# First expert layer of an audio tower: shared convolution as a TensorE loop, experts chosen in the router stage, ranks formed ahead of it

### What is the reference?

```python
def _L0_ffn_ref(x, rc_w1, rc_b1, rc_w2, rc_b2, sh_w1, sh_b1, sh_w2, sh_b2, e_w1, e_b1, e_w2, e_b2, ln_g, ln_b):
    ...
    rc = conv1d_same(xt, rc_w1, rc_b1)                      # router: 3 taps
    rc = jax.nn.gelu(rc, approximate=False)
    rc = conv1d_same(rc, rc_w2, rc_b2)                      # 3 taps, 10 experts
    logits = jnp.transpose(rc, (0, 2, 1)).reshape(-1, E)
    vals, idx = jax.lax.top_k(logits, K)                    # K = 2
    gv = jax.nn.softmax(vals, axis=-1)
    ...
    h = jax.nn.elu(jnp.einsum('nd,edh->enh', x2, e_w1) + e_b1[:, None, :])
    eo = jnp.einsum('enh,ehd->end', h, e_w2) + e_b2[:, None, :]
    y = jnp.einsum('end,ne->nd', eo, gates).reshape(B, T, d)
    sh = conv1d_same(xt, sh_w1, sh_b1)                      # shared path: 9 taps, 128 -> 512
    sh = jax.nn.silu(sh)
    sh = conv1d_same(sh, sh_w2, sh_b2)                      # 1 tap, 512 -> 128
    z = residual + y + jnp.transpose(sh, (0, 2, 1))
    ...                                                     # layer norm
```

### What was edited?

- The router stage picks the two experts (`max`, `max_index`) piece by piece, where the logits arise; `best` and `at` are handed on in place of the logits.
- The sorting constants are fetched ahead of the first convolution weights.
- VectorE forms the one-hots first, then splits piece 0 and the weights, then does the slots and the table, and only then the gates and the splits of pieces 1 to 3.
- TensorE ranks first, transposes the tokens second, waits for `table_ready` (the counts now lie in the bank of the first projection), and runs the convolution as a loop over batch entries: both halves, then both projections. The second half of it is the same loop, started after `yo_ready` as well as `hid_ready`.
- `h_done` and `y_done` start at 4 and 2, so that all waits of the loop are on positive values.
- GpSimd's gathers wait until the convolution of unit 4, the first one behind the expert blocks, is done (`h_full` at 20).

```diff
-            with dve.Fori(0, B) as b:
+            for b in range(B):
+                tiles = range(b * TILES, (b + 1) * TILES)
                 dve.wait_ge(l_done, b + 1)
-                nc.vector.tensor_tensor(lg[:, bass.ds(b * TILES, TILES), :], l_ps[:],
+                nc.vector.tensor_tensor(lg[:, b * TILES:(b + 1) * TILES, :], l_ps[:],
                                         b2[:, :].unsqueeze(1).to_broadcast([P, TILES, E0]), ALU.add).then_inc(lg_ready, 1)
-            dve.wait_ge(lg_ready, B + 1)
-
-
-def sorted_experts(nc, io, K, lg, y, xs, ys):
+                dve.wait_ge(lg_ready, b + 2)
+                for t in tiles:
+                    nc.vector.max(best[:, t, :], lg[:, t, :]).then_inc(best_ready, 1)
+                dve.wait_ge(best_ready, (b + 1) * TILES)
+                for t in tiles:
+                    nc.vector.max_index(at[:, t, :], best[:, t, :], lg[:, t, :]).then_inc(found, 1)
+            dve.wait_ge(found, TOK_TILES)
+
+
+def sorted_experts(nc, io, K, best, at, y, xs, ys):
 
     zT = K["zT"]
-    E, NB, UNITS, FIRST_UNITS = E0, NB0, 2 * B, 4
+    E, NB, UNITS, FIRST_B = E0, NB0, 2 * B, 2
+    FIRST_UNITS = 2 * FIRST_B
...
-            sp.dma_start(w1[0][:], io["sh_w1"][:, 0, :]).then_inc(w1_in[0], 16)
             sp.dma_start(sort_c[:], io["sort0"]).then_inc(consts_in, 16)
             sp.dma_start(lower_in[:], io["sort_lower"]).then_inc(consts_in, 16)
-            for k in range(1, TAPS_S):
+            for k in range(TAPS_S):
                 if k >= 3:
                     sp.wait_ge(w_split, k - 2)
                 sp.dma_start(w1[k % 3][:], io["sh_w1"][:, k, :]).then_inc(w1_in[k % 3], 16)
...
+            pool.wait_ge(h_full, FIRST_UNITS * HJ + HJ)
...
-            for n in range(TOK_TILES // 4):
-                if n >= 2:
-                    pe.wait_ge(z_tok_ready, n - 1)
-                for i in range(4):
-                    b, t = divmod(n * 4 + i, TILES)
-                    at_col = LEAD + b * LP + t * P
-                    mm = nc.tensor.transpose(tr[n % 2][:, i * P:(i + 1) * P], zT[:, at_col:at_col + P], K["ident"][:])
-                mm.then_inc(z_full, 1)
-
-            def conv(u):
-                b, i = divmod(u, 2)
+            def conv(b, i):
                 if i == 0:
                     pe.wait_ge(z_split, b + 1)
-                if u == FIRST_UNITS:
-                    pe.wait_ge(hid_ready, 2 * NB)
                 for j in range(HJ):
-                    if u >= 1:
-                        pe.wait_ge(h_done, (u - 1) * HJ + j + 1)
+                    pe.wait_ge(h_done, b * (2 * HJ) + (i * HJ + j + 1))
                     for k in range(TAPS_S):
-                        if u == 0 and j == 0:
+                        if i == 0 and j == 0:
                             pe.wait_ge(w_split, k + 1)
                         js = slice(j * P, (j + 1) * P)
-                        start = b * LP + i * HALF + LEAD + k - TAPS_S // 2
+                        start = i * HALF + LEAD + k - TAPS_S // 2
                         mm = three_passes(nc, hb[j][:, 0:HALF + 1], (w1h[:, k, js], w1l[:, k, js]),
-                                          [part[:, start:start + HALF + 1] for part in z_parts],
+                                          [part[:, bass.ds(b * LP + start, HALF + 1)] for part in z_parts],
                                           start=(k == 0), stop=(k == TAPS_S - 1))
                     mm.then_inc(h_full, 1)
 
-            def project(u):
-                if u == 0:
-                    pe.wait_ge(w_in, 48)
-                pe.wait_ge(h_done, (u + 1) * HJ)
-                if FIRST_UNITS <= u < FIRST_UNITS + 2:
-                    pe.wait_ge(yo_ready, NB)
-                if u >= 2:
-                    pe.wait_ge(y_done, u - 1)
+            def project(b, i):
+                pe.wait_ge(h_done, b * (2 * HJ) + (i * HJ + 2 * HJ))
+                pe.wait_ge(y_done, b * 2 + (i + 1))
                 for j in range(HJ):
-                    mm = nc.tensor.matmul(ob[u % 2][:, 0:HALF], w2[:, j, :], hid[u % 2][:, j, :],
+                    mm = nc.tensor.matmul(ob[i][:, 0:HALF], w2[:, j, :], hid[i][:, j, :],
                                           start=(j == 0), stop=(j == HJ - 1))
                 mm.then_inc(o_full, 1)
 
+            def convolve(b0, b1):
+                with pe.Fori(b0, b1) as b:
+                    conv(b, 0)
+                    conv(b, 1)
+                    project(b, 0)
+                    project(b, 1)
+
             def rank():
                 pe.wait_ge(both_ready, 1)
-                pe.wait_ge(z_tok_ready, TOK_TILES // 4)
-                counts = tr[0][:, 0:(TOK_TILES + 1) * E].rearrange("p (t e) -> p t e", e=E)
+                counts = ob[0][:, 0:(TOK_TILES + 1) * E].rearrange("p (t e) -> p t e", e=E)
...
-            conv(0)
             rank()
-            for u in range(1, FIRST_UNITS):
-                conv(u)
-                project(u - 1)
-            project(FIRST_UNITS - 1)
-            pe.wait_ge(y_done, FIRST_UNITS)
+            for n in range(TOK_TILES // 4):
+                if n >= 2:
+                    pe.wait_ge(z_tok_ready, n - 1)
+                for i in range(4):
+                    b, t = divmod(n * 4 + i, TILES)
+                    at_col = LEAD + b * LP + t * P
+                    mm = nc.tensor.transpose(tr[n % 2][:, i * P:(i + 1) * P], zT[:, at_col:at_col + P], K["ident"][:])
+                mm.then_inc(z_full, 1)
+            pe.wait_ge(w_in, 48)
+            pe.wait_ge(table_ready, 1)
+            convolve(0, FIRST_B)
+            pe.wait_ge(y_done, 2 * FIRST_B + 2)
...
-            for u in range(FIRST_UNITS, UNITS):
-                conv(u)
-                if u > FIRST_UNITS:
-                    project(u - 1)
-            project(UNITS - 1)
+            pe.wait_ge(hid_ready, 2 * NB)
+            pe.wait_ge(yo_ready, NB)
+            convolve(FIRST_B, B)
...
+            act.sem_inc(h_done, HJ)
...
+            dve.sem_inc(y_done, 2)
...
-            split_rows(0)
-            dve.wait_ge(z_split, 1)
-            for k in range(TAPS_S):
-                dve.wait_ge(w1_in[k % 3], 16 * (k // 3 + 1))
-                if k > 0:
-                    dve.wait_ge(w_split, k)
-                split(w1[k % 3][:], masked[:, 0:HID], w1h[:, k, :], w1l[:, k, :], w_split)
-
-            for t in range(TOK_TILES):
-                nc.vector.max(best[:, t, :], lg[:, t, :]).then_inc(best_ready, 1)
-            dve.wait_ge(best_ready, TOK_TILES)
-            for t in range(TOK_TILES):
-                nc.vector.max_index(at[:, t, :], best[:, t, :], lg[:, t, :]).then_inc(found, 1)
-            dve.wait_ge(found, TOK_TILES)
             nc.vector.tensor_tensor(g[:, 0, :].unsqueeze(2), best[:, :, 1:2], best[:, :, 0:1], ALU.subtract).then_inc(diff_ready, 1)
...
             c.link(nc.vector.memset(both[:, TOK_TILES, :], 0.0))
             nc.vector.tensor_tensor(both[:, 0:TOK_TILES, :], one[:, 0, :, :], one[:, 1, :, :], ALU.add).then_inc(both_ready, 1)
-            dve.wait_ge(exp_ready, 1)
-            c.link(nc.vector.tensor_scalar(ge[:, 1, :], ge[:, 0, :], 1.0, None, ALU.add))
-            c.link(nc.vector.reciprocal(g[:, 0, :], ge[:, 1, :]))
-            c.link(nc.vector.tensor_tensor(g[:, 1, :], g[:, 0, :], ge[:, 0, :], ALU.mult))
-
-            for b in range(1, B):
-                split_rows(b)
+            split_rows(0)
+            dve.wait_ge(z_split, 1)
+            for k in range(TAPS_S):
+                dve.wait_ge(w1_in[k % 3], 16 * (k // 3 + 1))
+                if k > 0:
+                    dve.wait_ge(w_split, k)
+                split(w1[k % 3][:], masked[:, 0:HID], w1h[:, k, :], w1l[:, k, :], w_split)
 
             dve.wait_ge(ranked, 1)
-            counts = tr[0][:, 0:(TOK_TILES + 1) * E].rearrange("p (t e) -> p t e", e=E)
+            counts = ob[0][:, 0:(TOK_TILES + 1) * E].rearrange("p (t e) -> p t e", e=E)
             c.link(nc.vector.tensor_copy(taken[:], counts[:, TOK_TILES, :]))
...
             nc.vector.tensor_copy(table[:], owner[:]).then_inc(table_ready, 1)
 
+            dve.wait_ge(exp_ready, 1)
+            c.link(nc.vector.tensor_scalar(ge[:, 1, :], ge[:, 0, :], 1.0, None, ALU.add))
+            c.link(nc.vector.reciprocal(g[:, 0, :], ge[:, 1, :]))
+            c.link(nc.vector.tensor_tensor(g[:, 1, :], g[:, 0, :], ge[:, 0, :], ALU.mult))
+
+            for b in range(1, B):
+                split_rows(b)
+
```

More of the change, by code:

```diff
@@ L1300, with conv_router @@
 ZERO_ROWS = 11
-def conv_router(nc, io, K, lg, xs):
+def conv_router(nc, io, K, best, at, xs):
     zT = K["zT"]
@@ L1312, in conv_router @@
         rc = a.sb("rc", [P, 1 + LP + 1])
+        lg = a.sb("lg", [P, TOK_TILES, E0])
         zeros = a.sb("zeros", [P, ZERO_ROWS * P])
@@ L1315, in conv_router @@
         l_ps = a.ps("l_ps", [P, TILES, E0])
-        w_in, filled, zeroed, xs_zero, conv_done, rc_done, l_done, lg_ready = (a.sem(n) for n in (
```

(22 more changed lines are left out.)

### What does the profiler show before the change?

How to read it: one execution, slowest core, us unless ns; L and a number is a source line. 1 busy time by engine, 2 the same in 40 slices (tenths; PEclk the granted TensorE clock), 3 DMA queues, 4 the chain that set the end, 5 groups by cost and what they waited for, 6 DMA issues and landing times. The chain is left out here.

```text
span 3432.5 us, 46388 instructions
## 1 busy us (share of the span) xinstructions
PE 2927.0 (85%) x15629; PEld 1888.1 (55%) x15629; DVE 1765.8 (51%) x3628; ACT 1350.9 (39%) x2746; POOL 116.9 (3%) x152
## 2 busy tenths in 40 slices
PE   5399999998599996758886899999499999949997
PEld 3144444444388893424444456665366666637775
DVE  3366565565244605441343577766377767542223
ACT  2155555554213412224222355554155555524443
POOL 0000000000032050000000000000100000000000
PEclk8589999999689997868766899999699999968998
DMA  2344444443124510001000313120232332101110
GB/s 89 103 137 137 137 137 135 134 134 105 71 85 132 187 39 4 0 0 43 7 0 5 137 67 134 67 94 40 68 92 64 81 71 67 29 5 75 73 49 23
DMA packets 151160, 262.32 MB, mean 76 GB/s; under 512 B 44316, under 2 KB 114844, under 8 KB 146508
## 3 DMA queue, kind: packets, MB, share of 16 engines
q1 hardware_dynamic: 140580, 244.65, 22.7%
q10 hardware_dynamic: 7360, 9.44, 0.9%
q0 software_dynamic: 3072, 6.30, 0.6%
HBM read 153.80 MB, written 69.35 MB: 65 GB/s over the span
## 5 line engine op out<-in xcount | busy, mean ns | idle before, releaser
L2536 ACT ACTIVATE lstm_gate<-lstm_g_ps,lstm_bias 128x373 f32<-128x373 f32 x368 | 209.8, 573 | 250.8 <-PE lstm_g_ps L2497 235.6
L927 DVE TENSOR_REDUCE rel_nmax<-rel_s_ps 128x1 f32<-128x746 f32 x192 | 179.2, 933 | 195.4 <-PE rel_s_ps L784 150.9
L3135 DVE TENSOR_REDUCE caus_nmx<-caus_a_ps 128x4 f32<-128x512 f32 (+5 forms) x352 | 215.9, 642 | 106.0 <-PE caus_a_ps L2951 103.3
L891 ACT ACTIVATE rel_probs<-rel_s_ps,rel_nmax 128x746 f32<-128x746 f32 x192 | 169.6, 883 | 253.1 <-DVE rel_nmax L927 150.4
L2497 PE MATMUL lstm_g_ps<-lstm_state,lstm_w 128*128 128x373 f32 x640 | 254.2, 479 | 6.7 <-DVE lstm_state L2619 4.1
L3086 ACT ACTIVATE caus_probsT<-caus_s_ps 128x512 f32<-128x512 f32 (+4 forms) x352 | 189.7, 558 | 149.6 <-PE caus_s_ps L2970 145.9
L2491 PE MATMUL lstm_g_ps<-lstm_xm,lstm_w 128*128 128x373 f32 x512 | 202.3, 477 | 0.0
L1237 ACT ACTIVATE moe_hid<-moe_h_ps,moe_w 128x373 f32<-128x373 f32 x256 | 135.4, 572 | 144.7 <-PE moe_h_ps L431 144.6
L2951 PE MATMUL caus_a_ps<-caus_ks,caus_qs 96*128 96x128 f32 (+6 forms) x768 | 180.1, 327 | 10.6 <-DVE caus_nmx L3135 10.5
L2970 PE MATMUL caus_s_ps<-caus_qs,caus_ks 98*128 98x128 f32 (+6 forms) x768 | 186.1, 333 | 0.5 <-ACT caus_probsT L3086 0.4
L1209 PE MATMUL moe_o_ps<-moe_hid,moe_w 128*128 128x373 f32 x512 | 170.6, 476 | 0.0
(11 more groups left out here) (445 smaller groups left out, 5490.0 us busy)
## 6 DMA issues: line engine op xcount, KB each, us to landing
lstm_row<-gates SPq DMA_DIRECT2D x16, 1536.0 KB, 13.8
moe_ew<-in_moe_w SPq DMA_DIRECT2D x33, 578.0 KB, 3.8
moe_gate<-gates SPq DMA_DIRECT2D x8, 1536.0 KB, 6.9
caus_qs<-caus_xh SPq DMA_DIRECT2D x128, 93.2 KB, 2.1
caus_ks<-caus_xh SPq DMA_DIRECT2D x128, 93.2 KB, 2.1
lstm_row<-gates SPq DMA_DIRECT2D x8, 1152.0 KB, 7.6
rel_shear<-rel_probs SPq DMA_DIRECT2D x32, 256.0 KB, 3.0
rel_bias<-rel_r_sb SPq DMA_DIRECT2D x32, 255.0 KB, 2.0
```

The lines of the kernel that those rows point to most:

```text
L891: nc.scalar.activation(probs[now.slot][:, t, 0:L], s_ps[t % 2][:, 0:L], ACT.Exp, bias=nmax[now.slot][:, t:t + 1], accum_out=sums[now.slot] ...
L927: nc.vector.tensor_reduce(nmax[now.slot][:, t:t + 1], s_ps[t % 2][:, 0:L], AX.X, ALU.max, negate=True).then_inc(max_ready, 1)
L2536: nc.scalar.activation(gate[x % 3][g][:], g_ps[n % RING][:, 0:HALF], ACT.Tanh if g == 2 else ACT.Sigmoid, bias=b[:, e, g:g + 1]).then_inc( ...
L3135: nc.vector.tensor_reduce(nmx[0:rows, slot, heads[0]:heads[-1] + 1, t:t + 1], heads_of(bank[0:rows, :], heads, k1 - k0), AX.X, ALU.max, ne ...
```

### How long did it take before?

| what | value |
|---|---|
| time, median of 3 runs | 3437.69 us (3435.16 to 3438.5) |
| the profiled execution | 3434.55 us, span 3432.5 us |
| TensorE busy over the span | 2927.0 us (85%) |
| VectorE / ScalarE / GpSimd busy | 1765.8 / 1350.9 / 116.9 us |
| mean granted clock, 960 to 1040 us | 0.91 (TensorE busy 76.02 of 80 us) |
| mean granted clock, 1075 to 1190 us | 1.00 |
| TensorE's waits for rows (`moe_x`) of the blocks, all | 12.2 us in 19 |

### Faster or slower?

Change in run time: +0.32%.

The changed kernel takes 3444.27 us (median of 21 runs, 3433.54 to 3453.46); the kernel before, run beside it, 3430.22 us (21 runs, 3423.41 to 3438.5). The ratio is 1.0032, with a 95% interval of 1.0022 to 1.0042: slower by 11 us, between 7.5 and 14.4. The means are 11.1 us apart, too, the two medians 14.05 us. The 3437.69 us that stand ahead of the prediction were the first three runs of the 21; the longer series puts the kernel before 7.5 us lower.

The account below looks back on a forecast made before the run. TensorE was taken as the limit, with VectorE deciding its start; 13.4 + 2.5 - 1.5 - 1.7 - 1.8 + 0.8 = 11.7 us more, 12.5 with loop starts, giving 3450 us, range 3443 to 3458.

Parts of the forecast that it names:

- The chain behind the wait: VectorE's work ahead of the first convolution: block table near 985 us, convolution starting 13.4 us later than before.
- The restart at the low clock: TensorE, idle some 15 us before the first convolution, restarts at the low clock: 2.5 us more.
- the ranking: TensorE's ranking matmuls now run in the idle time before the convolution: 1.5 us given back.
- Rows of the dispatch: Expert blocks' start: slots ready earlier, scatter no longer ends last, so 2.42 us of waiting shrinks to about 0.7.
- the last projections hide one activation, 0.9 us in either part: End of both convolution parts: the last projections hide one activation, saving 0.9 us in each, 1.8 in the sum.
- Waiting for the last output before the second part: Start of the second convolution part: it waits for the last output, about 0.8 us more.
- The loop costs next to nothing: TensorE's convolution loop: next to no cost itself; some cost for loop starts raised the sum from 11.7 to 12.5 us.
- the held-back gathers nothing: GpSimd's gathers: start some 19 us later but still end before the second convolution does.

### Why the prediction came out as it did

The main cause of the outcome is that TensorE, which had been convolving while VectorE was still splitting weights and forming ranks, now waits for both before it starts. In the changed kernel it sits idle for 14.79 us before the first convolution matmul, until the block table is written; just ahead of that wait in the program stands a second one, for the shared path's last weights, which ended 6.3 us earlier. With only the table wait moved into the loop, to the first projection, the kernel took 1.0016 times the time before, with both moved there 0.9992 (0.9982 to 1.0003), against 1.0032 for the change as made. The other way round, the old kernel with its ranks and that wait put ahead of the convolution took 1.0065. In the traces the two waits are worth 8.7 of the 11.2 us that the stage lost. The other 2.5 us are there with both moved, too; the last weight split then ends 4.7 us later than before, which fits, but no run isolates it.

Point by point, with every duration read from the router's first matmul to take out what the traces differ by ahead of it:

- **Direction and sum.** The forecast was slower by 11.7 us from the terms, 12.3 as given. Measured: 11.2 us in the traces, 11.1 between the means, 14.05 between the medians. The absolute time of 3450 us was 5.7 too high against 3444.27 because of its base: three runs of before had a median of 3437.69, twenty-one have 3430.22. With that base the forecast would have been 3442.5. That the sum came so close is in part luck: it holds one gain of 1.8 us that did not come, and two entries that came out 1.2 and 1.1 us better than forecast.
- **The chain behind the wait** (choosing, constants, one-hots, splits, ranks: table near 985, convolution 13.4 us later) was right as a mechanism. The table was written at 982.9, or 984.2 when shifted by 1.27 us, and the convolution began 0.7 us behind it. Its parts were off by more than their sum: the splits took 16.2 us instead of 18.1, since those 18.1 held some 2 us in which VectorE sat idle, mostly for weights, and the constants were waited for 3.29 us instead of 2 to 3.
- **The restart at the low clock** was put at 2.5 us and is 1.9. From the loop's first matmul to its first projection it took 38.78 us, and 4 x 2 groups of 27 matmuls at 4.61 us each are 36.9. The rows show the cause: the first taps start 0.94 us apart, later ones 0.51. The 0.91 that the estimate was drawn from is the old kernel's own spell at the low clock, 965.60 to 977.8 us, while it was paced by the splits; it says nothing of how long a restart takes.
- **Together** these two and the ranking (-1.5 us, gone into idle time) were put at +14.4 us; the end of the second unit came 13.2 us later.
- **Rows of the dispatch** (-1.7 us) was right: the wait of 2.42 us became 0.70.
- **The failed step: the last projections hide one activation, 0.9 us in either part.** This term of -1.8 us measured 0. From the second unit's end to the blocks' start the time fell by 1.7 us, which is the rows' part alone; the second part took 91.2 us before and after. The old kernel ran the projection of the unit before last ahead of the last one, and its two stood in the trace as one run of 16 matmuls without a gap, so the activation was hidden already. The changed kernel has the same run. The lines of before and of after:

```profile
1052.51 5.19 PE L1562 MATMUL moe_ob<-moe_hid,moe_w 128*128 128x373 f32 x16
1064.41 5.19 PE L1551 MATMUL moe_ob<-moe_hid,moe_w 128*128 128x373 f32 x16
```

- **Waiting for the last output before the second part** (+0.8 us) shows as 1.13 us: 0.56 us of waiting, as in the kernel with the loop written out, and 0.6 us for the start of the loop. Yet from the blocks' start to the second convolution the time fell by 0.3 us. What made up for the wait is a term that the prediction did not have. In the old kernel the 2.42 us of waiting for rows also took the clock down: behind it, from 1060.2 to 1063 us, 0.50 was granted, and behind the 0.70 us of the changed kernel 1.00. TensorE's busy time from the blocks' start to the second convolution fell from 130.00 to 128.53 us by it. The window of before, with the granted clock behind the five engines' busy times:

```profile
1060.20:1063.00 2.80, 2.67 (x8) 1.93 (x9) 0.00 (x0) 2.03 (x3) 0.00 (x0) 0.50 0.43 125
```

- **The loop costs next to nothing, the held-back gathers nothing.** For the gathers this was right: without the hold the kernel took 1.0034. The loop costs 0.6 us at each of its two starts, 1.2 in all, where the forecast had 0.8 us for the starts on top of its terms; written out, the kernel took 1.0030, which can't be told from 1.0032. In the Trainium skill, "Advanced Engine Details and Errata", section Control Flow Timing, a compare-and-branch is given as about 108 ns, which for four turns would be an estimate of 0.4 us; no run here shows so little by itself, and the 0.6 us of a start is more than one such branch.

The new theory that had to be corrected on the way was that one wait made the loss. The two stood one above the other in the program, and the trace names only the one that ends last.

### What carries over to other kernels?

When a wait that guards a buffer is hoisted from the point of use to the front of a loop, price it by what the producer has still to do at that moment, in the order of its own program: here a table that VectorE forms in 5.4 us stood behind 16.2 us of unrelated splits. Bringing a result forward helps only if nothing that used to run beside it is put behind it. Before removing a wait that the trace blames, look what stands next to it: another that ended a little earlier takes its place. Where the trace shows a wait of the matmul engine, look also at the granted clock behind it: here one of 2.42 us cost 1.5 us more in slower matmuls. And read a stage from an event just ahead of the change; the spans differed by 6.3 us where the stage differed by 11.2.

### What did the runs show of the hardware that was not expected?

- TensorE's clock does not need a long idle stretch to fall. With both waits moved, TensorE was fed a tap each 1.6 us from 973.47 on, with 0.8 us idle between them; at 979.84 the pair of matmuls took 0.99 us instead of 0.60, and from 979.9 to 985.5 a granted 0.50 stands, that is 1.2 in place of 2.4 GHz. The full rate was back at 985.6, after 5.8 us of work without a gap. The kernel before does the same: paced by the splits, its pairs take 0.99 us from 965.60 on, and 0.50 is granted until 977.8. In the changed kernel, after 14.79 us of idleness, the full rate was back 3.8 us after the start (983.58 to about 987.4). The Trainium skill, "TensorE: Matmul & The Clock Gate", Part 1, describes a gate with two states, full and half rate, set by how busy the engine has been; the two levels in these rows agree with that.
- Single waits of little over 2 us took it down as well: 2.42 us for rows in the kernel before, with 0.50 granted from 1060.2 to 1063, and 2.12 us in the kernel with the loop written out, with 0.63 from 1151 to 1155.5.
- An early start that is then fed slowly is worth less than it looks: from the router's first matmul, moving both waits let the convolution start 15.1 us earlier (58.20 against 73.30), but the blocks only 9.2 us (150.87 against 160.02). Most of the difference is the pace of the splits, some 1 us the longer stay at 1.2 GHz (5.8 us against 3.8, each costing half of itself).
- Matmuls with addresses from a loop register ran as tightly as written-out ones: a group of 27 took 4.61 us in both forms. The start of the hardware loop cost 0.6 us each time, and its return nothing that shows.
